# Half-height transposes, double-width products, layers placed by group, and the last gather on SyncE in a recommendation tower

## The edit

A transpose works on 64 rows of the gathered tile instead of 128, once for each half, into two PSUM banks; a unit then has two sets of two banks instead of one of three banks, ScalarE copies the first half of each unit and VectorE the second. Nine of the sixteen groups (0 to 4, 7, 8, 11, 12) multiply two samples' columns by themselves in one product of 64 columns, of which the two diagonal 32x32 blocks are copied out; the others stay with 32 columns. Products of the previous group are cut up between the transposes of a group. The layers of chunks 0 to 2 go to listed places (group, unit). The id spreads take fp32r operands, the warm-up is 8 and 7 products instead of 30, and fillers are put at other places. The last of the 104 gathers is done by SyncE as 128 transfers of one row, after its loads. The indices of the later groups and of the shared gather are computed by VectorE after the first one-hot, and its cast of the few ids waits for the first gather's start.

```diff
+    TPG = TPQ * QPG                       # 8
-    BANKS = 3
+    SETS = 2
-    WARM_UP = 30
-    FILLERS = 8
+    WARM_UP = 8
+    KEEP_WARM = 7
+    FILLERS = 6
+    UNIT_FILLERS = 4
+    PACKS = ((6, 0), (10, 0), (12, 3))
+    FIRSTS = (((6, 1), (6, 2), (6, 3)), ((10, 1), (10, 2), (10, 3)), ((13, 0), (13, 1), (13, 2)))
+    FIRST_STEPS = (0, 1, 3, 4)
+    SECONDS = ((7, 2), (11, 2), (14, 0))
+    THIRDS = ((8, 2), (12, 0), (14, 2))
+    FLIPS = (5, 9, 12)
+    IDS_AT_ONCE = 16
...
-        turned = psum("turned", [P, BANKS, KD, 2 * P])
-        gram = psum("gram", [P, 2, QPG, TPQ, P])
+        turned = psum("turned", [P, SETS, 2, 4 * P])
+        gram = psum("gram", [P, 2, TPG, HP])
+        spare = psum("spare", [P, N1, P])
...
+        def is_wide(g):
+            return g < GPC + 1 or g % GPC in (3, 0) and g < GROUPS - 1
...
# SyncE, after the weights
+            sp.wait_ge(sp_ids_in, 16)
+            for f in range(FPG):
...
+                for b0 in range(0, QUAD, IDS_AT_ONCE):
+                    at = f * QUAD + b0
+                    _, its = nc.values_load_multi_w_load_instructions(
+                        sp_ids[0:1, at:at + IDS_AT_ONCE], engines=[mybir.EngineType.SP], min_val=0, max_val=count - 1,
+                        skip_runtime_bounds_check_because="every id is a row of its table")
+                    for n in range(IDS_AT_ONCE):
+                        sp.dma_start(sp_rows[at + n:at + n + 1, :], table[bass.ds(its[n], 1), :]
+                                     ).then_inc(sp_rows_in, 16)
...
# GpSimd
-                for n in range(GPP):
+                for n in range(GPP if p < PAIRS - 1 else GPP - 1):
...
# TensorE: spread_ids, turn, multiply
-                    its, over = ids_few_f[:, :], spread_sb[:, k, :]
+                    its, over = ids_few_r[:, :], spread_r[:, k, :]
...
-                if u >= BANKS:
-                    p0, i0 = (u - BANKS) // UPP, (u - BANKS) % UPP
-                    pe.wait_ge(parts_act if by_act(i0) else parts_dve, unit_copies(p0, i0))
+                if u >= SETS:
+                    p0, i0 = (u - SETS) // UPP, (u - SETS) % UPP
+                    pe.wait_ge(parts_act, act_copies(p0, i0))
+                    pe.wait_ge(parts_dve, u - SETS + 1)
...
                     for kd in range(KD):
-                        half, at = (0, kd * P) if r == SHARED else (kd, n * P)
-                        last = nc.tensor.transpose(turned[:, u % BANKS, half, at:at + P],
-                                                   rows[:, p % ROW_PAIRS, r, kd * P:(kd + 1) * P], ident[:, :])
+                        for half in range(2):
+                            its = slice(half * HP, (half + 1) * HP)
+                            bank = turned[:, u % SETS, half, n * P:(n + 1) * P]
+                            last = nc.tensor.transpose(bank.rearrange("p (f k b) -> p f k b", k=KD, b=QUAD)[:, :, kd, :],
+                                                       its_rows[its, kd * P:(kd + 1) * P],
+                                                       ident[its, its])
...
+                        if is_wide(g):
+                            for c in range(2):
+                                row = tile * FPG + 2 * c
+                                its = e[:, g // 2 % 2, g % 2, kd, row * F:(row + 2) * F]
+                                last = nc.tensor.matmul(gram[HP * c:HP * (c + 1), first_bank(g), tile, :], its, its,
+                                                        start=(kd == 0), stop=(kd == KD - 1))
...
+                for n, i in enumerate(units):
                     turn(g // 2, i)
+                    if g == 0 and n or (g, n) in ((GROUPS - 2, 1), (GROUPS - 2, 2), (GROUPS - 1, 0)):
+                        keep_warm(UNIT_FILLERS)
+                    if 0 < g <= LATE:
+                        multiply(g - 1, TPG * n // len(units), TPG * (n + 1) // len(units))
+                    for c in range(CHUNKS - 1):
+                        if (g, n) == PACKS[c]:
+                            pack(c)
+                        if (g, n) in FIRSTS[c]:
+                            step = FIRSTS[c].index((g, n))
+                            first_layer(c, FIRST_STEPS[step], FIRST_STEPS[step + 1])
+                        if (g, n) == SECONDS[c]:
+                            second_layer(c)
+                        if (g, n) == THIRDS[c]:
+                            third_layer(c)
...
# ScalarE (half 0) and VectorE (half 1)
+                copy(gathered_half(p, i, 0), turned_half(p, i, 0)).then_inc(parts_act, 1)
+                nc.vector.tensor_copy(gathered_half(p, i, 1), turned_half(p, i, 1)).then_inc(parts_dve, 1)
```

More of the change, by code:

```diff
@@ L131, in dlrm_tower @@
         rows_in = sem("rows_in")
+        sp_ids_in = sem("sp_ids_in")
+        sp_rows_in = sem("sp_rows_in")
         ids_odd_in = sem("ids_odd_in")
@@ L229, in ids_bank, with first_bank, wide_products, wide_sums @@
         def ids_bank(k):
[L231 to L239, removed]
+            bank = (turned[:, 0, 0, :], turned[:, 0, 1, :], p1[:, :, :].rearrange("p n b -> p (n b)"),
+                    spare[:, :, :].rearrange("p n b -> p (n b)"))[k % SMALL]
+            return bank[0:VP, :]
+        def is_wide(g):
+            return g < GPC + 1 or g % GPC in (3, 0) and g < GROUPS - 1
+        def first_bank(g):
+            bank = 0
+            for x in range(1, g + 1):
+                bank = 1 - bank if is_wide(x - 1) else bank
+            return bank
+        def wide_products(g, n):
+            lanes = slice(n * QUAD, (n + 1) * QUAD)
+            return gram[lanes, first_bank(g), :, n % 2 * F:(n % 2 + 1) * F].rearrange("p t j -> p j t")
+        def wide_sums(g, n):
+            t0 = g % GPC * TPG
+            return sums[n * QUAD:(n + 1) * QUAD, g // GPC % 2, :, t0:t0 + TPG]
+        def narrow_bank(g, q):
+            bank = gram[:, (first_bank(g) + q) % 2, :, :]
+            return bank.rearrange("p (t x) b -> p t (x b)", x=2)[:, :, 0:F]
+        def narrow_products(g, q):
+            return narrow_bank(g, q).rearrange("p t j -> p j t")
+        def narrow_sums(g, q):
             t0 = (g % GPC * QPG + q) * TPQ
-            return sums[:, g // GPC % 2, :, t0:t0 + TPQ].rearrange("p j t -> p t j")
+            return sums[:, g // GPC % 2, :, t0:t0 + TPQ]
         def lookup_bank(k, kd):
-            return gram[:, k % 2, kd, :, :].rearrange("p t b -> p (t b)")
+            return (turned[:, 1, kd, :], gram[:, kd, :, :].rearrange("p t b -> p (t b)"))[k % 2]
         def lookup_columns(k, kd):
@@ L386, in turn @@
-                last.then_inc(turned_ready, 1)
[L388 to L396, removed]
+                if u >= SETS:
+                    p0, i0 = (u - SETS) // UPP, (u - SETS) % UPP
+                    pe.wait_ge(parts_act, act_copies(p0, i0))
+                    pe.wait_ge(parts_dve, u - SETS + 1)
+                elif u == 1:
+                    pe.wait_ge(looked, (LOOKUPS - 1) * KD)
@@ new lines, in turn @@
+                for n, r in enumerate(UNITS[i]):
+                    its_rows = rows[:, p % ROW_PAIRS, r, :]
+                    if (p, r) == (PAIRS - 1, GPP - 1):
+                        its_rows = sp_rows
+                        pe.wait_ge(sp_rows_in, 16 * P)
+                    else:
+                        pe.wait_ge(row_in[p % ROW_PAIRS][r], 16 * (p // ROW_PAIRS + 1))
+                    for kd in range(KD):
+                        for half in range(2):
[4 more added lines that the diff above has]
+                                                       ident[its, its])
@@ new lines, in turn, with wait_sums, multiply @@
+                last.then_inc(turned_ready, 1)
+            def wait_sums(g, q):
+                if g and not is_wide(g - 1):
+                    pe.wait_ge((sums_act, sums_dve)[q], g)
+                elif g + q > 1:
+                    pe.wait_ge(sums_act, g - 1 + q)
+                    pe.wait_ge(sums_dve, g - 1 + q)
+            def multiply(g, t0, t1):
+                for tile in range(t0, t1):
+                    q, t = tile // TPQ, tile % TPQ
+                    if tile == 0:
+                        pe.wait_ge(parts_act, act_parts(g))
+                        pe.wait_ge(parts_dve, dve_parts(g))
+                    if t == 0 and (q == 0 or not is_wide(g)):
+                        wait_sums(g, q)
+                    for kd in range(KD):
+                        if is_wide(g):
[4 more added lines that the diff above has]
+                                                        start=(kd == 0), stop=(kd == KD - 1))
+                        else:
@@ L397, in multiply @@
                             for n in range(FPG):
-                                row = (q * TPQ + t) * FPG + n
-                                its = e[:, g // 2 % 2, kd, g % 2, row * F:(row + 1) * F]
-                                last = nc.tensor.matmul(gram[QUAD * n:QUAD * (n + 1), g % 2, q, t, 0:F], its, its,
+                                row = tile * FPG + n
```

(144 more changed lines are left out.)

133 lines of the change are left out of this document (72 added, 61 removed).

## What the kernel has to compute

```python
e = jnp.stack([tbl_f[ids[:, f]] for f in range(32)], axis=1)    # 512 x 32 x 256, f32
dots = jnp.einsum('bnd,bmd->bnm', e, e)
z = dots[:, iu, ju]                                            # iu < ju: 496 pairs
h = jnp.concatenate([z, dense_ctx], axis=1)                    # 512 x 512
h = jnp.maximum(h @ W_top1 + b_top1, 0.0)                      # 512 x 512
h = jnp.maximum(h @ W_top2 + b_top2, 0.0)                      # 512 x 256
y = h @ W_top3                                                 # 512 x 1
```

## Where the time went without the edit

| what | us | how to read it |
|---|---|---|
| median of three runs | 165.8 | 163.93 to 167.65 |
| the profiled execution's own time | 165.79 | granted TensorE clock 0.969 |
| its span in the trace | 163.9 | first to last instruction |
| TensorE busy, matmuls | 141.7 | 86% of the span |
| GpSimd busy | 102.9 | 63%; 104 gathers |
| VectorE busy | 75.8 | 46% |
| ScalarE busy | 69.5 | 42% |
| chain that ended last, TensorE's share | | 80%, 8% issue |

### One profiled run, no edit

How to read it: one execution, slowest core, us unless ns; L and a number is a source line. 1 busy time by engine, 2 the same in 40 slices (tenths; PEclk the granted TensorE clock), 3 DMA queues, 4 the chain that set the end, 5 groups by cost and what they waited for, 6 DMA issues and landing times.

```text
span 163.9 us, 6158 instructions
## 1 busy us (share of the span) xinstructions
PE 141.7 (86%) x2726; PEld 117.9 (72%) x2726; DVE 75.8 (46%) x167; ACT 69.5 (42%) x170; POOL 102.9 (63%) x108
## 2 busy tenths in 40 slices
PE   7969999999999995989898896896975995887694
PEld 7727768687888884778688785795853894776593
DVE  2139937697989713334821333702228011034621
ACT  0482467668484638343415263313522304054010
POOL 0777777777777777777777777777777775000000
PEclk9996999999999999999999999999999599789999
DMA  3999999999779653334333433433343333000000
GB/s 82 263 253 240 260 251 236 275 233 243 186 210 235 164 144 118 100 100 119 113 100 106 119 105 102 112 115 101 105 117 110 100 109 114 7 4 4 4 0 2
DMA packets 9547, 21.97 MB, mean 134 GB/s; under 512 B 3370, under 2 KB 4014, under 8 KB 9443
## 3 DMA queue, kind: packets, MB, share of 16 engines
q0 software_dynamic: 4992, 13.64, 31.4%
q1 hardware_dynamic: 3847, 7.82, 19.3%
q10 hardware_dynamic: 682, 0.12, 0.6%
HBM read 21.57 MB, written 0.00 MB: 132 GB/s over the span
## 4 chain that ended last, share of the span: by engine, by line
PE 80%; issue 8%; ACT 6%; DVE 5%; DVEq 0%; ACTq 0%
PE gram L369 28%; PE gram L400 17%; PE turned L384 11%; PE p L418 7%; PE p L426 4%; PE turned L439 3%; PE turned L359 3%; ACT front L516 3%; PE gram L497 2%; DVE front L678 2%; PE p L410 1%; DVE front L664 1%; ACT looked_up L516 1%; DVE front L670 1%; PE turned L504 1%
## 5 line engine op out<-in xcount | busy, mean ns | idle before, releaser
L347 POOL DMA_INDIRECT rows<-tables,idx x96 | 94.5, 984 | 32.5 <-issue 28.0
L400 PE MATMUL gram<-front 128*32 128x32 f32 x2048 | 28.4, 201 | 11.0 <-issue 8.0
L400 PEld LDWEIGHTS gram<-front 128*32 128x32 f32 x2048 | 23.6, 111 | 16.6 <-issue 11.4
L664 DVE COPY front<-turned 128x512 f32<-128x512 f32 x32 | 21.5, 685 | 27.2 <-PE turned L384 27.2
L384 PE MATMUL turned<-ident,rows 128*128 128x128 f32 x208 | 29.4, 286 | 4.1 <-DVE front L664 2.5
L369 PE MATMUL gram<-one_hot,small_hi 125*128 125x512 f32 x96 | 31.0, 405 | 1.5 <-DVE small_lo L658 1.5
L369 PE MATMUL gram<-one_hot,small_lo 125*128 125x512 f32 x96 | 30.3, 398 | 0.0
L384 PEld LDWEIGHTS turned<-ident,rows 128*128 128x128 f32 x208 | 24.0, 146 | 6.6 <-DVE front L664 3.4
L516 ACT ACTIVATE front<-turned 128x512 f32<-128x512 f32 (+1 forms) x24 | 12.6, 531 | 29.9 <-PE turned L384 29.9
L655 DVE TENSOR_SCALAR one_hot<-ids_all,small_rows_sb 125x512 fp32r<-125x512 f32 x48 | 23.5, 490 | 2.9 <-DMA small_rows_sb<-small_rows 2.7
L658 DVE TENSOR_TENSOR small_lo<-front,small_hi 125x256 fp32r<-125x256 f32 x48 | 20.2, 420 | 8.9 <-ACT small_hi L516 8.8
(11 more groups left out here) (59 smaller groups left out, 76.5 us busy)
## 6 DMA issues: line engine op xcount, KB each, us to landing
front<-small_tables SPq DMA_DIRECT2D x6, 448.0 KB, 15.8
front<-tables SPq DMA_DIRECT2D x4, 448.0 KB, 28.7
rows<-tables,idx POOLq DMA_INDIRECT x96, 3.7
front<-small_tables SPq DMA_DIRECT2D x4, 224.0 KB, 4.1
w_sb<-w SPq DMA_DIRECT2D x1, 512.0 KB
w_sb<-w_pairs SPq DMA_DIRECT2D x9, 48.0 KB
front<-small_tables SPq DMA_DIRECT2D x4, 104.0 KB
front<-tables SPq DMA_DIRECT2D x2, 104.0 KB
```

The costliest lines, as they stand in the source:

```text
L347: pool.indirect_dma_start(rows[:, p % ROW_PAIRS, n, :], None, tables, bass.IndirectOffsetOnAxis(its, 0)).then_inc(row_in[p % ROW_PAIRS][n] ...
L400: last = nc.tensor.matmul(gram[QUAD * n:QUAD * (n + 1), g % 2, q, t, 0:F], its, its, start=(kd == 0), stop=(kd == KD - 1))
L664: nc.vector.tensor_copy(gathered_unit(p, i), unit_turned(p, i)).then_inc(parts_dve, 1)
```

## Measured

The kernel now needs 5.8% less time.

| | median us | lowest to highest |
|---|---|---|
| before | 165.24 | 163.93 to 167.65, 4 runs |
| changed | 155.18 | 154.53 to 155.94, 4 runs |

The ratio is 0.942, interval 0.933 to 0.950: faster by 5.8%. This ratio (which takes 164.67 us for the kernel before) and the medians of the experiments leave out executions over 1.5% longer than the fastest of the same kernel on the same chip, while the ranges in brackets hold all of them. The profiled execution took 155.94 us, its span is 154.1 us against 163.9. On other chips the kernel before gave 161 to 168 us, so an experiment is compared with the kernel before on its own chip.

The account below looks back on a forecast made before the run. TensorE bound the kernel before; its 15 to 20 us of savings were capped at 8 to 9 by the gathers. Gathers to about 138.7, half a microsecond, tail 14.7: span 154, plus 1.9, 156; predicted 156.5 us, range 153.5 to 162.

Parts of the forecast that it names:

- TensorE sets the end before, some 8 us behind the gathers: After the lookups, kernel before: TensorE reaches the last transposes at 148.17 us, some 8 us behind GpSimd's gathers.
- The start gives 2 us: Before the first group: reduced-precision-input id spreads and the shorter warm-up start save 2 us.
- A wide group's products take 1.7 us, a narrow one's 2.2, and 2,048 products become 1,184, which gives 4 us: TensorE's group products: 32 double-width ones replace 128 narrow ones in nine groups, saving 4 us.
- Fewer instructions halve the unexplained idle: TensorE ahead of products: fewer instructions should halve the 7.4 us of idle with no releaser.
- Half-height transposes give 5 to 13 us: TensorE's group transposes: twice as many, half the rows and columns each, on row halves that can overlap, 5 to 13 us less.
- Then the gathers bind: End of the group work: TensorE's 15 to 20 us gain exceeds the 8 to 9 available, so GpSimd's gathers limit.
- the 131 of the forecast: SyncE's weight transfers, free from about 53 us: 128 single-row transfers at 0.61 us median issue would end by 131.
- The last gather lands at 138.7 us, and the tail stays at 14.7: End of the kernel: one gather fewer ends GpSimd's stream 1.26 us earlier, about 138.7; the tail stays 14.7 us.
- The feared case: TensorE's half-height transposes do not overlap, 127 ns each, adding 26 us against some 13 saved: about 178 us; slower, chance 0.11.

## Looking back

### Why the prediction was right or wrong

It gave 156.5 us, and 155.18 was measured. The two ends of the argument held: TensorE set the end before, the gathers set it after. Of the steps between, the start and the products were far off, and the total hardly depended on them: it was capped at what the gathers allow, so it needed only that TensorE gain more than 8 to 9 us by any means. That a start of more than three times its forecast size made up for the products is luck.

- *TensorE sets the end before, some 8 us behind the gathers.* Right. Its last transposes ended at 149.2 us, the last gather landed at 140.3, and the chain of waits had 80% TensorE.
- *The start gives 2 us.* Wrong, and the largest miss: the first group's transposes are reached at 56.2 us, not 63.4, 7.2 us. The term counted the spreads and left out that the first lookup had stood behind the 30 warm-up products, the f32 spreads and four casts of ids on ScalarE in a row (3.9 us), and the copies between lookups and groups (1.6 us).
- *A wide group's products take 1.7 us, a narrow one's 2.2, and 2,048 products become 1,184, which gives 4 us.* Wrong in each number. 64 wide products take 2.02 us. 128 narrow ones take 1.24 us without a gap; the 2.2 had stalls in it. 2,048 recorded products became 576 + 896 = 1,472, as each f32 product leaves two records, the wide ones too. In the kernel before, with wide products alone, eight wide groups took 16.2 us, where the same eight had taken 16.3 narrow with their stalls: nothing instead of 4 us.
- *Fewer instructions halve the unexplained idle.* Right in direction and too small in weight. It went from 8.0 us to none ahead of products, and it is the part on which the rest hangs. With all products narrow again the changed kernel took 161.1 us, 5.9 more.
- *Half-height transposes give 5 to 13 us.* Right for the transposes themselves: between products eight halves take 0.39 us, and in the same kernel with transposes of 128 rows again four whole ones take 0.59; their busy time from 60 to 140 us is 22.2 and 30.5 us. Little of it shows in the time. With whole ones TensorE no longer waited for gathers (3.6 us with halves), and its last transposes ended 0.7 us earlier. That kernel took 156.9 us, 1.7 more than the changed one, on another chip. In its trace the loss lies in the last first layer, in a stretch at the lower clock, but two executions without such a stretch took 156.7 and 156.9, so the cause of the 1.7 us is open.
- *Then the gathers bind.* Right. With the last pair's gathers left out it took 153.3 us, 1.9 less; with the last gather back on GpSimd 156.6, 1.4 more, where 1.25 was forecast. SyncE's rows were all issued by 117.4 us, 0.5 us apart, well inside the 131 of the forecast.
- *The last gather lands at 138.7 us, and the tail stays at 14.7.* Both missed and cancelled. It landed at 139.73, 4.5 us after its start. The forecast took 2.7 us, which was the shortest of all landings before. The tail was 13.8.
- The feared case, half-height transposes at 127 ns each and 178 us, did not come: each took some 50 ns.

The main cause is a pair of parts that gain nothing singly: a group phase that starts 7.2 us earlier, and double-width products that use fewer instructions, so that TensorE is seldom held by its own instruction stream. The earlier start alone, in the kernel before, took 164.4 us beside 163.2. In an execution of it that took 167.5 us the idle ahead of products had risen from 8.0 to 14.0 us, and the time at the lower clock from 10 to 20 us. The wide products alone took 163.0 beside 162.3 (ratio 1.004, 0.997 to 1.010): the stalls fell from 8.0 to 3.2 us, and the longer products took as much back. Together they took 156.1 beside 162.3, with none of the rest of the change (in both kernels with wide products alone half of each wide product's blocks was not copied out), and there the gathers set the end. What is left beside the changed kernel is 0.9 us by the times, on two chips; one gather fewer on GpSimd made 1.4, also across two chips. The places of the layers and the fillers were not tried alone.

Why stalls grew when the start moved is settled only in part. 42 small instructions ahead of the groups took the time from 164.4 to 161.4 us and the stalls from 14.0 (in the execution of 167.5 us) to 5.4 us, although they also delayed the groups by 3.3 us. That points to the place of the borders between instruction pieces, on one such shift and on another chip. Against the kernel before on that chip, 160.8 us, this shifted start gained nothing either.

### What to carry to other kernels

Idle without a releaser in the middle of a burst of short products is worth laying beside the instruction queue's transfers: if it ends a fixed time after one, the lever is fewer and longer instructions, even if they compute more than is needed. Judge such a change together with what it makes room for, since here both halves measured as nothing alone and 6 us as a pair. And take the time of a short product from a stretch without a stall: the burst of 128 that looked like 2.2 us was 1.24.

### What the runs showed of the hardware

- TensorE stalls on its own instructions. Pieces of 16,384 bytes take about 1.0 us, and TensorE resumed 1.2 to 1.6 us after one had come, in 17 of 20 long idles. Without a gap, 128 products of 32 columns and their weight loads, about 256 instructions, are used up in 1.24 us.
- The last part of a gather comes late beside an instruction piece. The changed kernel's last gather has 15 of its 16 parts landed by 137.97 us and the last at 139.73, with a piece under way from 137.10 to 138.48. Of the 47 gathers after 62 us with 12 or more parts recorded, 23 had no piece under way from 1.2 us before their first landing on, and their last part came at most 0.25 us after the one before it. With a piece under way it came up to 2.2 us after. In the run with whole transposes the last gather had no piece beside it and landed within 0.3 us, at 137.43. So most of the last wait for gathers, 1.8 us, is one late part. The Trainium skill, in "Trainium Kernel Development and Optimization", section "Key Constraints", states that transfers issued from the queues of SyncE, ScalarE and GpSimd all run on the same 16 DMA engines and interleave. One late part of sixteen fits such sharing with the instruction queue, which no run here tests by itself.
- TensorE could also have been held there by the same instruction piece, as it resumed 1.3 us after the piece had come. Against that speaks the run without the last pair's gathers: a piece came from 137.69 to 138.63 us, and TensorE made its last transposes without a stop.
- 64 recorded products of 64 columns, two side by side, take 2.02 us, 31.6 ns each; 128 of 32 columns, four side by side, take 1.24 us without a gap, 9.7 ns each. So the same blocks cost 1.6 times the time.
- At the start, products of 16 columns were no faster than products of 256: the 8 of 256 columns and the 21 of 16 behind them started 213 ns apart, but for one gap in each. In the kernel before, 30 products of 256 columns started 213 ns apart up to the 16th and about 120 ns apart after it.
